# Decoder kernel on 8 cores: one block for all stages, layer norm tile by tile, fewer fillers ahead of the scan

### What is the reference?

```python
x = x + _L0_attn_ref(_layernorm(x), Wq, Wk, Wv, Wo)                 # 16 heads of 16
x = x + _L0_xattn_ref(_layernorm(x), fside, ctx_1024)               # int8-style quantised gated layer
x = x + _L0_ffn_ref(_layernorm(x), w_gate, w_up, w_down)            # 2:4 sparse hidden
x = x + _L1_attn_ref(_layernorm(x), ...)                            # Mamba: conv, softplus, scan
x = x + _L1_xattn_ref(_layernorm(x), ctx_1024, Wq, bq, Wk, bk)      # context attention
x = x + _L1_ffn_ref(_layernorm(x), router_weight, ...)              # 32 experts, top 4, one shared

# sparse feed-forward
h = silu(x @ w_gate) * (x @ w_up)
out = sparsify_2to4(h) @ w_down          # the two largest of each four are kept

# Mamba
x = resid * rsqrt(mean(resid * resid) + eps) * norm_w
skip = x @ W_skip.T
x = silu(conv(x @ W_in.T) + conv_b)      # 4 taps along the sequence
delta = softplus(x @ W_d1.T @ W_d2.T + b_d2)
Bt, Ct = x @ W_Bm.T, x @ W_Cm.T
h = exp(d_t * A) * h + (d_t * x_t) * b_t # scan over 256 positions, 512 channels x 16 states
y = (sum over states of h * c_t) + x * W_D
out = resid + (y * silu(skip)) @ W_out.T
```

### What was edited?

All stages share one block, so no engine waits for the others at a stage's end; a stage that reads the result of the one before waits on its semaphore. The sum `X + output` is moved from the end of a stage to the start of the next and done tile by tile, each tile followed by its own statistics; the outputs of the attention and of the sparse layer go to one bank per tile, and each tile has its own power on GpSimd. In the quantised stage the clears come behind the first pair of roots, and the low part of one expert piece moves there from the end of attention. The sparse stage takes the high and low part of its input from PSUM, without the copy to `xnT`. In Mamba the first convolution input is copied in two halves. Fillers: 12 to 7, 11 to 8 and 9 to 7 in the quantised stage, 12 to 8 ahead of the sparse one's turn, 14 to 9 ahead of Mamba's, none in place of three times 3 between the products on x2, and 4 in place of 9 ahead of the first transposed dx. The last expert slices are loaded when their places come free, in another order.

```diff
-    def statistics(self, eng, h):
+    def statistics(self, eng, h, ready=None):
 
         nm, i = self.nm, h - self.tiles[0] + 1
+        if ready is not None:
+            eng.wait_ge(ready, i)
         eng.bn_stats(nm.stats[:, h, :], nm.X[:, h, :]).then_inc(self.stats_r, 1)
         eng.wait_ge(self.stats_r, i)
         eng.bn_aggr(nm.mv[:, h, :], nm.stats[:, h, :]).then_inc(self.mv_r, 1)
+        eng.wait_ge(self.mv_r, i)
...
-        eng.tensor_tensor(nm.rstd[:, at], nm.ve[:, at], nm.mhalf[:, at], ALU.pow).then_inc(self.rstd_r, 1)
...
+        for i, h in enumerate(self.tiles if only is None else only):
+            eng.wait_ge(self.ve_r, i + 1)
+            eng.tensor_tensor(nm.rstd[:, h:h + 1], nm.ve[:, h:h + 1], nm.mhalf[:, 0:1], ALU.pow).then_inc(self.rstd_r, 1)
...
@@ attention, the tensor engine
-                    mm = eng.matmul(NT[:, h * D:(h + 1) * D], xoT[:, k, h * P:(h + 1) * P], w["wo"][0][:, k, :],
+                    mm = eng.matmul((NT, M)[h][:, 0:D], xoT[:, k, h * P:(h + 1) * P], w["wo"][0][:, k, :],
                                     start=(k == 0), stop=(k == KD - 1))
-            mm.then_inc(o_ps, 1)
+                mm.then_inc(o_ps, 1)
@@ attention, the vector engine
-            for n in range(3):
+            for n in range(2):
                 split.low(eng, "dve", n)
-            eng.wait_ge(o_ps, 1)
-            eng.tensor_tensor(nm.X[:, :, :], nm.X[:, :, :], NT[:, :].rearrange("p (h f) -> p h f", h=TT),
-                              ALU.add).then_inc(x_added, 1)
...
@@ quantised
             ln.root(eng)
-            nm.sems.clear_stale(eng)
             eng.wait_ge(rt_r, 1)
             eng.tensor_tensor(root[:, :, :], ratio[:, :, :], nm.halves[:, :, :], ALU.pow).then_inc(root_r, 1)
+            nm.sems.clear_stale(eng)
...
             for h in range(TT):
-                ln.statistics(eng, h)
-            ln.plus_eps(eng)
+                eng.wait_ge(attention_ps, h + 1)
+                eng.tensor_tensor(nm.X[:, h, :], nm.X[:, h, :], attention_out[h][:, 0:D], ALU.add).then_inc(x1_added, 1)
+                ln.statistics(eng, h, x1_added)
+                ln.plus_eps(eng, h)
             ln.scaled(eng)
...
@@ sparse, the scalar engine and the vector engine
-            eng.activation(nm.xnT[:, :, :], LN[:, :].rearrange("p (k t) -> p k t", k=KD), ACT.Copy).then_inc(xnT_r, 1)
-            eng.wait_ge(xnT_r, 1)
-            eng.activation(xH[:, :, :], nm.xnT[:, :, :], ACT.Copy).then_inc(xh_r, 1)
+            eng.activation(xH[:, :, :], LN[:, :].rearrange("p (k t) -> p k t", k=KD), ACT.Copy).then_inc(xh_r, 1)
...
-            eng.tensor_tensor(xL[:, :, :], nm.xnT[:, :, :], xH[:, :, :].bitcast(F32), ALU.subtract).then_inc(xl_r, 1)
+            eng.tensor_tensor(xL[:, :, :], LN[:, :].rearrange("p (k t) -> p k t", k=KD), xH[:, :, :].bitcast(F32),
+                              ALU.subtract).then_inc(xl_r, 1)
...
@@ Mamba
-            eng.tensor_tensor(both[:, :], ms[:, :], nm.mhalf[:, :], ALU.pow).then_inc(both_r, 1)
-            ln.root(eng)
+            for h in range(TT):
+                eng.wait_ge(ms_r, h + 1)
+                eng.tensor_tensor(both[:, h:h + 1], ms[:, h:h + 1], nm.mhalf[:, 0:1], ALU.pow).then_inc(both_r, 1)
+            ln.root(eng, (OWN,))
...
                 bc_mm = eng.matmul(BC[0:2 * NS, 0:S], w["m_bc"][0][:, e, :], x2[:, e, :], start=(e == 0), stop=(e == KE - 1))
-                if e < KE - 1:
-                    nm.warm(eng, O, 3)
             bc_mm.then_inc(bc_ps, 1)
...
             z(3)
-            nm.warm(eng, SPARE, 9)
+            nm.warm(eng, SPARE, 4)
             turn(0)
...
-                eng.activation(cin[:, e, :, KC - 1:], rows, ACT.Copy).then_inc(cin_r, 1)
+                for h in (0, OWN) if e == 0 else ():
+                    eng.activation(cin[:, e, h, KC - 1:], rows[:, h, :], ACT.Copy).then_inc(cin_r, 1)
+                if e:
+                    eng.activation(cin[:, e, :, KC - 1:], rows, ACT.Copy).then_inc(cin_r, 1)
...
@@ experts
-            for n in range(EARLY_SLICES + 2, N):
+            for n in (EARLY_SLICES + 3, EARLY_SLICES + 2, EARLY_SLICES + 4):
+                eng.wait_ge(*room[n])
                 eng.dma_start(split.slices[n][0][:, :], dram[f"experts{n}"]).then_inc(split.slices[n][1], 16)
...
@@ build
+        block = ctx.enter_context(nc.Block())
```

More of the change, by code:

```diff
@@ L124, in statistics, with plus_eps, root @@
         eng.bn_aggr(nm.mv[:, h, :], nm.stats[:, h, :]).then_inc(self.mv_r, 1)
[L126 to L135, removed]
-        eng.tensor_tensor(nm.rstd[:, at], nm.ve[:, at], nm.mhalf[:, at], ALU.pow).then_inc(self.rstd_r, 1)
+        eng.wait_ge(self.mv_r, i)
+    def plus_eps(self, eng, h):
+        nm = self.nm
+        eng.tensor_scalar(nm.ve[:, h:h + 1], nm.mv[:, h, 1:2], EPS_LN, None, ALU.add).then_inc(self.ve_r, 1)
+    def root(self, eng, only=None):
+        nm = self.nm
+        for i, h in enumerate(self.tiles if only is None else only):
+            eng.wait_ge(self.ve_r, i + 1)
+            eng.tensor_tensor(nm.rstd[:, h:h + 1], nm.ve[:, h:h + 1], nm.mhalf[:, 0:1], ALU.pow).then_inc(self.rstd_r, 1)
     def scaled(self, eng):
         nm = self.nm
-        eng.wait_ge(self.rstd_r, 1)
-        for h in self.tiles:
+        for i, h in enumerate(self.tiles):
+            eng.wait_ge(self.rstd_r, i + 1)
             eng.tensor_scalar(nm.XN[:, h, :], nm.X[:, h, :], nm.mv[:, h, 0:1], nm.rstd[:, h:h + 1],
@@ L226, with attention @@
 DVE_LOWS = tuple(n for n in range(Split.PIECES * (len(SLICES) - PLAIN)) if n not in POOL_LOWS)
-def attention(nc, nm, w, gate_parts, up_parts, split, experts, dram):
+def attention(nc, block, nm, w, gate_parts, up_parts, split, experts, dram):
     with ExitStack() as ctx:
@@ L643, in _, with quantised @@
             split.high(eng, 2)
-def quantised(nc, nm, w, split):
+        return (NT, M), o_ps, x_added
+def quantised(nc, block, nm, w, split, before):
     with ExitStack() as ctx:
@@ L670, in quantised @@
         dg2_r, row2_r, ws_r, yy_r, y_r, x_r = sems("diag2 row2 w_row out y x")
-        block = ctx.enter_context(nc.Block())
+        attention_out, attention_ps, x1_added = before
         fsT, ctxT = w["fsT"][0], w["ctxT"][0]
@@ L687, in _ @@
         def _(eng):
-            nm.warm(eng, Y, 12)
+            nm.warm(eng, GU, 7)
             ln.turn(eng, LN)
-            nm.warm(eng, Y, 11)
+            nm.warm(eng, GU, 8)
             for bank, o, ready in ((XB, 0, xs_op), (WB, 1, ws_op)):
@@ L740, in _ @@
             mm.then_inc(yy_r, 1)
-            nm.warm(eng, LN, 9)
+            nm.warm(eng, LN, 7)
         @block.scalar
@@ L858, in _, with sparse @@
                                          ALU.mult, ALU.mult).then_inc(y_r, 1)
-            eng.wait_ge(y_r, TT)
-            eng.tensor_tensor(nm.X[:, :, :], nm.X[:, :, :], yd[:, :, :], ALU.add).then_inc(x_r, 1)
-def sparse(nc, nm, w, gate_parts, up_parts, split):
+        return yd, y_r, x_r
+def sparse(nc, block, nm, w, gate_parts, up_parts, split, before):
     PAIR = {(a, b): 3 * a + b - 1 for a in range(3) for b in range(a + 1, 4)}
@@ L874, in sparse @@
         SG = sb("s_silu", [P, 2, S])
+        wait_tile = sb("s_cleared_mark", [1, 1])
         WON = sb("s_won", [P, FQ, 9, S], BF16)
@@ L881, in sparse @@
         ln = LayerNorm(nm, "ln2")
-        xnT_r, xh_r, xl_r, gu_ps, sg_r, ab_r, h_r, won_r, first_w1_r, first_w2_r, w1_r, w2_r, hs_r, o_ps, x_r = (
-            nm.sems.new(f"s_{n}") for n in ("xnT_r", "x_high_r", "x_low_r", "gate_up_ps", "silu_r", "abs_r", "h_r", "won_r", "first_sums1_r", "first_sums2_r", "sums1_r",
+        xh_r, xl_r, gu_ps, sg_r, ab_r, h_r, won_r, first_w1_r, first_w2_r, w1_r, w2_r, hs_r, o_ps, x_r = (
+            nm.sems.new(f"s_{n}") for n in ("x_high_r", "x_low_r", "gate_up_ps", "silu_r", "abs_r", "h_r", "won_r", "first_sums1_r", "first_sums2_r", "sums1_r",
                                                    "sums2_r", "kept_r", "down_ps", "x_r"))
-        block = ctx.enter_context(nc.Block())
+        quant_out, quant_r, x2_added = before
+        cleared = nm.cleared
         def won(q, a, b):
@@ L914, in _ @@
             nm.sems.clear_stale(eng)
+            eng.memset(wait_tile[:, :], 0.0).then_inc(cleared, 1)
         @block.tensor
@@ L939, in downs @@
                     for t in range(TT):
[L940 to L944, removed]
+                        mm = eng.matmul((OUT, LN)[t][:, 0:D], HS[:, q, j, t * P:(t + 1) * P], w["f_down"][0][:, n, :],
+                                        start=(n == 0), stop=(n == FF // P - 1))
+                        if q == FQ - 1 and i == 3:
+                            mm.then_inc(o_ps, 1)
+            nm.warm(eng, GU[NB - 1], 8)
             ln.turn(eng, LN)
@@ L991, in _ @@
             for h in range(TT):
-                ln.statistics(eng, h)
-            ln.plus_eps(eng)
+                eng.wait_ge(quant_r, h + 1)
+                eng.tensor_tensor(nm.X[:, h, :], nm.X[:, h, :], quant_out[:, h, :], ALU.add).then_inc(x2_added, 1)
```

(40 more changed lines are left out.)

25 lines of the change are left out of this document (12 added, 13 removed).

### Where does the old version spend its time?

How to read it: one execution, slowest core, us unless ns; L and a number is a source line. 1 busy time by engine, 2 the same in 40 slices (tenths; PEclk the granted TensorE clock), 3 DMA queues, 4 the chain that set the end, 5 groups by cost and what they waited for, 6 DMA issues and landing times. The chain is left out here.

```text
span 208.5 us, 3810 instructions; the slowest of 8 cores (203.1 to 208.5 us)
## 1 busy us (share of the span) xinstructions
PE 189.8 (91%) x1337; PEld 166.0 (80%) x1337; DVE 149.4 (72%) x338; ACT 113.6 (54%) x244; POOL 57.2 (27%) x64
## 2 busy tenths in 40 slices
PE   8899999979698979997899989989899799999994
PEld 7786656659687969967866878989799679999993
DVE  2348778284777656985784899999997668878732
ACT  2245877845546435402475798785850179557230
POOL 1310056602000100002110099898984110000000
PEclk9999999999999999999999999999999998888887
DMA  7899999970000000000000420000414169000000
GB/s 110 309 326 310 327 326 327 330 272 21 0 0 0 3 0 0 3 0 0 0 5 0 116 86 5 0 2 3 163 64 163 67 191 318 21 3 0 0 0 28
DMA packets 4802, 20.32 MB, mean 97 GB/s; under 512 B 928, under 2 KB 1584, under 8 KB 3120
## 3 DMA queue, kind: packets, MB, share of 16 engines
q1 hardware_dynamic: 4784, 20.08, 29.6%
HBM read 19.94 MB, written 0.14 MB: 96 GB/s over the span
## 5 line engine op out<-in xcount | busy, mean ns | idle before, releaser
L1511 DVE TENSOR_TENSOR_SCAN m_h<-m_decay,m_u 128x256 f32<-128x256 f32 x64 | 37.5, 660 | 0.0
L1393 ACT ACTIVATE m_decay<-m_deltaT,m_A 128x256 f32<-128x256 f32 x64 | 26.7, 498 | 1.8 <-DVE m_h L1511 1.8
L1258 PE MATMUL m_u<-m_b_diag,m_dxT 128*128 128x256 f32 x128 | 19.4, 294 | 3.2 <-DVE m_dxT L1476 2.1
L202 ACT ACTIVATE experts_high<-experts 128x768 fp32r<-128x768 f32 (+1 forms) x27 | 20.1, 789 | 4.0 <-PEq L236 2.3
L209 DVE TENSOR_TENSOR experts_low<-experts,experts_high 128x768 fp32r<-128x768 f32 (+1 forms) x24 | 20.6, 894 | 0.1
L1258 PEld LDWEIGHTS m_u<-m_b_diag,m_dxT 128*128 128x128 f32 x128 | 16.3, 189 | 5.2 <-DVE m_h L1511 3.3
L1178 POOL TENSOR_TENSOR m_h<-m_h,m_C 128x512 f32<-128x512 f32 x15 | 19.0, 1283 | 3.7 <-DVE m_h L1511 3.7
L1273 PE MATMUL m_y<-m_h,identity 128*128 128x128 f32 x128 | 16.7, 276 | 0.1
L1273 PEld LDWEIGHTS m_y<-m_h,identity 128*128 128x128 f32 x128 | 15.4, 192 | 0.3 <-POOL m_h L1178 0.3
L1760 DVE SCALAR_TENSOR_TENSOR e_act<-e_up,e_share,e_silu 128x96 f32<-128x96 f32 (+2 forms) x34 | 8.9, 319 | 8.2 <-ACT e_silu L1698 6.5
L105 PE MATMUL q_out<-ones 128*128 128x128 f32 x110 | 13.2, 276 | 1.0 <-PEq L236 1.0
(11 more groups left out here) (350 smaller groups left out, 495.6 us busy)
## 6 DMA issues: line engine op xcount, KB each, us to landing
experts<-in_experts SPq DMA_DIRECT2D x9, 1152.0 KB, 16.6
f_gate<-in_f_gate SPq DMA_DIRECT2D x1, 1024.0 KB, 10.5
f_up<-in_f_up SPq DMA_DIRECT2D x1, 1024.0 KB, 12.9
f_down<-in_f_down SPq DMA_DIRECT2D x1, 1024.0 KB, 15.4
m_C<-c_scratch SPq DMA_DIRECT2D x1, 1024.0 KB, 5.9
wq<-in_wq SPq DMA_DIRECT2D x1, 512.0 KB, 6.8
wk<-in_wk SPq DMA_DIRECT2D x1, 512.0 KB, 7.7
m_in<-in_m_in SPq DMA_DIRECT2D x1, 512.0 KB, 16.1
```

The lines of the kernel that those rows point to most:

```text
L202: eng.activation(high[:, at], whole[:, at], ACT.Copy).then_inc(self.high_r, 1)
L1258: mm = eng.matmul(U[k % 2][:, t * TB * NN:(t + 1) * TB * NN], dxT[:, e, t, a, :], M[:, q, t, :, :], start=(a == 0), stop=(a == 1))
L1393: op = eng.activation(dec[:, k % ND, n, :], delta[:, e, :], ACT.Exp, scale=A[:, at:at + 1])
L1511: op = eng.tensor_tensor_scan(hb[k % NB][:, n, :], dec[:, k % ND, n, :], ins[:, n, :], 0.0, ALU.mult, ALU.add)
```

### How long did it take before?

| | |
|---|---|
| time, median of 3 runs | 209.66 us (208.96 to 210.32) |
| the profiled execution's own time | 210.31 us |
| its span on the slowest core | 208.5 us (cores: 203.1 to 208.5) |
| busy share PE / DVE / ACT / POOL | 91% / 72% / 54% / 27% |
| granted TensorE clock, 46.2 to 166.6 us | 1.00 of full speed |
| granted TensorE clock, 166.6 to 208.5 us | 0.83 |

### What was predicted before the run?

Short dependent steps across engines were taken to bound the kernel up to the experts stage, then TensorE from 166.6 us. Terms 1.55 + 1.1 + 0.45 + 1.75 + 0.65 + 0.25 = 5.75 us, less 0.5, gave 204.4 us, range 202.2 to 206.8.

### What happened to the run time?

New time over old: 0.9613, so faster.

The changed kernel takes 204.69 us in the median of its 4 executions (201.19 to 212.00), the kernel before 209.74 us beside it (208.96 to 210.32). The ratio is 0.9613, with an interval of 0.9559 to 0.9666; at 209.7 us that is 8.1 us less. The ratio rests on the executions in which no die ran at a lower clock than the other; two of the four executions of the changed kernel, at 207.84 and 212.00 us, are not in it.

What follows compares the result with a forecast made beforehand.

Steps and rivals of the forecast that it cites:

- the step that took the experts stage as untouched: Experts stage, from 166.6 us: TensorE itself is the chain that ended last, and the change hardly touches it; no gain counted.
- The shorter path: Waits saved at the stage borders and ahead of the scan: 5.75 us in sum, before half a microsecond is taken off.
- Fillers ahead of the scan: Mamba: fillers in TensorE's queue delay the last x2 product by 1.75 us and the transposition of dx by 0.65.
- Borders by tiles, without the block's end: Stage borders: tile 0 is added while tile 1 is still multiplied, so layer norms end earlier; 1.0 us at attention to quantised.
- the first border: Attention to quantised stage: scaled XN about 1.0 us earlier by tiles, and 0.55 us more from moving the clears.
- at the second: Into the sparse stage: 0.5 us, as y is ready only at its old time, plus 0.60 from the dropped copy: 1.1.
- at the third: Sparse stage to Mamba: 0.45 us saved, since GpSimd now has three short roots in series.
- at the last: Border into the experts stage, up to the router's product: 0.25 us saved.
- The semaphore clears moved behind the roots: Quantised stage: roots started at 51.34 though their ratio was ready near 50.6; with the clears behind, 0.55 us saved.
- the half microsecond taken off for extra instructions and queue waits: Whole path: half a microsecond deducted from the summed 5.75 us for extra dependent instructions and queue waits.
- The rival, that fewer fillers bring a lower clock: Before the scan or at borders: TensorE's clock falls, eating the gain; about 210.5 us; chance of over 1% slower 0.03.

### Why was the prediction wrong?

The forecast was 204.4 us, with a range down to 202.2; by the ratio the changed kernel takes 201.6 us. The direction was right. What failed is the step that took the experts stage as untouched, and, within the path ahead of it, one term. The measured gain has two causes: a path to the experts stage that is 5.9 us shorter on an undisturbed core, 2.4 of it from fillers that no longer stand ahead of ready products, and a TensorE clock that more often stays at 1.00 in that stage, where it had been 0.81 on most cores, which is worth 4.4 us to a core that had it.

**The shorter path: right in size, with one term that failed.** The forecast was 5.75 us by adding up waits, less half a microsecond. On cores with no disturbed clock the experts stage begins 5.88 us earlier (165.38 to 159.50 us). Whole executions with no core pair at a lowered clock say the same: 206.43 and 207.11 us for the kernel before (on another chip), 201.19, 201.55 and 203.40 for the changed one.

- Fillers ahead of the scan, forecast 2.4 us, measured 2.39: with those two edits alone in the old kernel the stretch from the first product on the convolution's weights to the first scan took 17.54 us in place of 19.82, and the kernel 206.9 us. The products on x2 stood behind fillers in TensorE's in-order queue; without them the last one starts 0.05 us behind its input, where it was 1.84.
- Borders by tiles, without the block's end: forecast 1.0 at the first border, measured 1.15; 1.1 and 1.35 at the second, 0.65 of it from the dropped copy, measured alone; 0.45 and 0.75 at the third; 0.25 and 0.17 at the last. How much of this is the tiles and how much the missing end of the block was not separated.
- The semaphore clears moved behind the roots, forecast 0.55 us, gave nothing (0.01): this term failed. The roots on GpSimd began 0.7 us nearer to the ratio, but took 1.66 us in place of 1.01, beside the low part of an expert piece that the change also put on VectorE there. With the clears moved and no piece beside them the roots took 1.01 us and the scales came 0.67 us earlier; a later root of two columns, with no piece beside it, took 0.70 us in the changed kernel as before, so the shared block does not slow a root. The Trainium skill, in "SBUF — State Buffer", section "SBUF: two separate sides", says that a VectorE operation with two inputs in SBUF and a GpSimd operation that reads SBUF share one port pair, which one of them holds for its whole instruction while the other waits; the trace agrees, as the subtraction ran from 47.99 to 48.94 us and the roots ended 0.87 us behind it, at 49.81.
- That the sum fits is in part luck: the 0.55 us that did not come were made up by 0.15, 0.25 and 0.30 us more than forecast at the first three borders, 0.27 us were gained ahead of the first border, where nothing was forecast, and the half microsecond taken off for extra instructions and queue waits shows nowhere as a loss of that size (the one stretch that grew, the sparse stage up to its last kept values, grew by 0.21).

**The experts stage: the step that failed.** The forecast took the stage from 166.6 us on as hardly touched, with no term for it: TensorE was the chain there, and the same products stay. But its 41.9 us held a TensorE clock of 0.81 of full speed, on six of eight cores, and the table of the kernel before showed 0.83 for that stretch. At 1.00 the stage takes 37.5 us. The lowered clock was rarer under the changed kernel: it met 6 of 40 core pairs in ten executions, with 4 more whose whole span was lower still (5 of 24 and 2 more on one chip, where it met 19 of 28 pairs of the old one). As the slowest core counts, one such pair is enough: only 2 of 41 executions of the old kernel on three chips had no lowered pair. Its undisturbed executions, about 207.0 us, lie 2.7 us below its median of 209.7; the changed kernel's have their median at 201.55 us. So the 8.1 us are about 5.5 us of path and the rest, about 2.7, of clock; both are estimates, as the undisturbed executions are few and come from several chips.

Why the clock is more often kept is shown for the old kernel only: the time of the last load. Before, three expert slices were fetched beside the first 10 us of the experts stage; they moved 258 GB/s between 170 and 175 us, in that window the mean clock was 0.83, and it stayed at 0.81 to the end, when the load was long over. With that load alone moved about 5 us forward in the old kernel, none of 48 pairs stood at 0.966 (24 of 92 without the edit), on an unchanged path, and the median went from 210.89 to 207.33 us; 8 pairs stood lower still, against 13, and the edit changed nothing there that could be seen. In the changed kernel the load is not shown to be the cause. With the late load put back, 6 of 16 pairs were at 0.966 against 5 of 24; with the late load and the border fillers put back, 3 of 24, and in one profile all eight cores kept 1.00 while the load moved up to 370 GB/s beside the first products. With the early load kept and all fillers back, 6 of 16 pairs were still at 0.966 (19 of 28 for the old kernel on that chip). All fillers and the late load back, with the shared block, the tiles, the moved clears and the high part straight from PSUM kept, had the share of the old kernel, 12 of 48 against 24 of 92. So, as far as these counts go, neither block and tiles nor the load alone accounts for it; the thinned fillers ahead of the scan, or load and fillers together, may have a part, the counts don't separate them, and the cause of the rarer drop in the changed kernel stays open.

**The rival, that fewer fillers bring a lower clock: half right.** It came true at the borders. On some cores of the changed kernel the clock stood at half, 1.2 GHz, for about 3 us near 53 and near 73 us, behind stretches in which TensorE was idle for 2 us or busy for half the time; a core with both dips began the experts stage 2.3 us late. With the border fillers back the dips were gone on all eight cores, the start of the experts stage was the same (159.56 against 159.50 us), and executions with no pair at the lower clock took 200.54 to 201.12 us, on another chip, against 201.19 to 203.40. So thinning these fillers was the one part of the change that was seen to cost time. Ahead of the scan, where the forecast feared it too, the clock stayed at 1.00.

### What carries over to other kernels?

A filler stands in the same queue as real work: compare the time at which the input of the product behind it was ready with the time at which that product started, and take fillers out only where the second is later; where a filler ends in an idle gap, taking it out saves nothing and may cost the clock. Before a stage is called bound by TensorE and untouched, look at the clock it is granted there and at what else runs beside it, since a stage at 0.81 had 10% of its time to give back here (41.9 against 37.5 us). When the slowest of eight cores is the metric, count in how many executions and on how many cores a lowered clock occurs, and compare undisturbed cores with undisturbed cores to see the path itself. And undo the edit that kept a clock up in one kernel in the other one too: here the late load put back in the changed kernel gave no clear answer.

### What did the runs show of the hardware that was not expected?

- The 0.81 clock came to pairs of cores. In the profiled execution of the kernel before, cores 2 and 3 stood at 0.966 on the whole and cores 0 and 1 of the same die at 1.00; in the counts the two cores of a pair went together. The Trainium skill, in "TensorE: Matmul & The Clock Gate", section "Seeing it yourself", describes a peak-current limiter that takes a whole die to 13/16 of the clock when three of its cores run dense matmuls; the 0.81 agrees with 13/16, the whole die does not.
- The same kernel met different odds on different chips: 19 of 28, 21 of 44 and 24 of 92 pairs at 0.966 for the kernel before.
- In the old kernel the lowered clock came with the time of the DMA traffic beside the products: 0 of 48 pairs at 0.966 with a DMA share of 0.14 between 170 and 175 us on core 6, 24 of 92 with one of 0.96 there. A share of 0.94 between 165 and 170 us did not lower it, and on cores 0 and 1 of the old kernel shares of 0.82 and 0.73 between 170 and 175 us did not either. Once lowered, the clock stayed at 0.81 to the end of the span, from 185 us on with no DMA traffic at all.
- Roots of 4 columns on GpSimd took 1.66 us beside a VectorE subtraction of 768 columns and 1.01 us without one.
